# A macaron layer on one core: front and experts in one block, and the attention in the same block as the second feed-forward

**Profile.** How to read it: one execution, slowest core, us unless ns; L and a number is a source line. 1 busy time by engine, 2 the same in 40 slices (tenths; PEclk the granted TensorE clock), 3 DMA queues, 4 the chain that set the end, 5 groups by cost and what they waited for, 6 DMA issues and landing times. The chain is left out here.

```text
span 1637.1 us, 23879 instructions
## 1 busy us (share of the span) xinstructions
PE 1478.5 (90%) x8434; PEld 1238.1 (76%) x8436; DVE 1104.7 (67%) x2094; ACT 1026.2 (63%) x2046; POOL 783.6 (48%) x655
## 2 busy tenths in 40 slices
PE   5999969999994799999999999895999969998996
PEld 4877758888883678877887887773887749887885
DVE  4659858887681466766766665664559857886684
ACT  5861538887682476666666666654763427886684
POOL 0114226756753775565556655420113234757664
PEclk9999989999996899999999999997999989999998
DMA  7736479999984101111111111015654558999994
GB/s 277 227 127 210 116 245 294 291 294 270 259 212 92 39 27 65 35 44 52 39 40 65 39 40 40 26 39 220 223 180 146 155 182 239 295 290 253 266 274 65
DMA packets 113205, 257.60 MB, mean 157 GB/s; under 512 B 21216, under 2 KB 22176, under 8 KB 112832
## 3 DMA queue, kind: packets, MB, share of 16 engines
q1 hardware_dynamic: 90560, 204.16, 38.1%
q0 software_dynamic: 22528, 51.92, 15.2%
HBM read 187.27 MB, written 68.76 MB: 156 GB/s over the span
## 5 line engine op out<-in xcount | busy, mean ns | idle before, releaser
L987 DVE TENSOR_TENSOR e_w_lo<-e_raw,e_w_hi 128x1024 fp32r<-128x1024 f32 x192 | 233.8, 1219 | 33.6 <-ACT e_w_hi L923 30.1
L1488 POOL TENSOR_SCALAR t_prob<-t_prob,t_inv 128x128 f32<-128x128 f32 (+7 forms) x128 | 112.0, 875 | 221.4 <-DVE t_inv L1393 221.4
L923 ACT ACTIVATE e_w_hi<-e_raw 128x1024 fp32r<-128x1024 f32 x192 | 202.3, 1055 | 21.1 <-PEq L273 21.1
L899 POOL DMA_INDIRECT e_xg<-htab,slots x128 | 157.3, 1229 | 94.1 <-ACT e_y L952 38.2
L1061 PE MATMUL e_ps_gate<-e_xt,e_w_hi 128*128 128x384 f32 x512 | 164.6, 384 | 0.0
L357 POOL TENSOR_SCALAR d_inter<-d_inter 128x512 f32<-128x512 f32 x32 | 26.4, 826 | 269.5 <-DVE d_inter L521 269.4
L1061 PE MATMUL e_ps_up<-e_xt,e_w_hi 128*128 128x384 f32 x512 | 151.6, 361 | 0.0
L906 POOL DMA_INDIRECT out<-e_y,slots x64 | 105.3, 1646 | 77.3 <-DMA out<-e_y,slots 59.9
L1288 ACT ACTIVATE t_prob<-a_wide,t_neg_max,a_q_scale 128x128 f32<-128x128 f32 (+7 forms) x128 | 106.5, 832 | 53.7 <-DVE t_neg_max L1387 53.4
L906 POOL DMA_INDIRECT x_after_ffn<-e_y,slots x64 | 103.5, 1617 | 76.6 <-DMA x_after_ffn<-e_y,slots 61.6
L1062 PE MATMUL e_ps_gate<-e_xt,e_w_lo 128*128 128x192 f32 x512 | 132.9, 260 | 0.0
(11 more groups left out here) (218 smaller groups left out, 4466.6 us busy)
## 6 DMA issues: line engine op xcount, KB each, us to landing
e_raw<-in_w_experts SPq DMA_DIRECT2D x192, 512.0 KB
htab<-d_h SPq DMA_DIRECT2D x16, 1024.0 KB, 5.1
d_x<-in_x SPq DMA_DIRECT2D x16, 512.0 KB, 7.1
d_xs<-in_x SPq DMA_DIRECT2D x32, 256.0 KB, 3.5
x_after_ffn<-d_xs SPq DMA_DIRECT2D x32, 256.0 KB, 3.2
q_x<-x_after_ffn SPq DMA_DIRECT2D x32, 256.0 KB, 3.0
t_res<-x_after_ffn SPq DMA_DIRECT2D x32, 256.0 KB, 2.6
x_after_attention<-t_res SPq DMA_DIRECT2D x32, 256.0 KB, 2.0
```

Of the source, the lines that this page charges most:

```text
L899: pool.indirect_dma_start(xg[e % GATHERED][q][:, :], None, htab, row).then_inc(gathered[e % GATHERED], 16)
L923: act.activation(third(w_hi[e % 2], c), third(raw[e % 3], c), ACT.Copy).then_inc(hi_ready, 1)
L987: dve.tensor_tensor(third(w_lo[e % 2], c), third(raw[e % 3], c), third(w_hi[e % 2], c).bitcast(F32), ALU.subtract).then_inc(lo_ready, 1)
L1488: pool.tensor_scalar(prob[:, u, 0:width(i)], prob[:, u, 0:width(i)], inv[:, u:u + 1], 1.0, ALU.mult, ALU.mult).then_inc(p_ready, 1)
```

**Old kernel.**

| what | us |
| --- | --- |
| time of the kernel, median of 3 | 1647.26 (1637.87 to 1650.64) |
| the profiled execution's own time | 1639.03 |
| its span | 1637.1 |
| TensorE busy | 1478.5 (90%) |
| VectorE busy | 1104.7 (67%) |
| ScalarE busy | 1026.2 (63%) |
| GpSimd busy | 783.6 (48%) |
| DMA, mean rate over the span | 157 GB/s |

**Computes.**

```python
x = x + 0.5 * _L0_ffn_ref(_layernorm(x), ...)
x = x + _L0_attn_ref(_layernorm(x), ...)
x = x + 0.5 * _L0_ffn_ref(_layernorm(x), ...)

def _L0_ffn_ref(x, ...):
    scores = sqrt(softplus(h @ gate_w.T))
    topk_idx = top_k(scores + bias, 6)            # weights: scores, summed to 1, times 1.5
    xb = zeros((E, CAP + 1, H)).at[eid, pos].set(h_rep)
    yb = (silu(xb @ w_gate) * (xb @ w_up)) @ w_down
    routed = (yb[eid, pos] * w_slot).sum over the six
    shared = clip(silu(h @ sg.T) * (h @ su.T), -10, 10) @ sd.T
    return routed + shared

def _L0_attn_ref(x, ...):                         # 4 heads of 128, one key and value head
    q, k = rope(rmsnorm(x @ wq) * gq), rope(rmsnorm(x @ wk) * gk)
    return softmax(causal(q @ k.T * 128 ** -0.5)) @ (x @ wv) @ wo
```

**Patch.** The front and the experts of a layer are put in one block, and the attention shares its block with the second front and its experts. In place of the ends of blocks there are waits on semaphores: the gathers wait for `slots`, for the stored rows and weights; ScalarE's first weight split waits for the last up product of the shared expert; the load of the third expert's weights waits for that product and for the gather of the second expert; the first down product of the experts waits for the last output of the shared expert. The gathered rows `xg` are allocated last. The rows and norms of the front move to a class `Normed` with fixed places in the memory; in the second layer its groups 0 and 1 are loaded in the attention after the store of its tile 20, their norms are taken in steps 24 to 28 of 32, and group 0 is normalised in step 30. The semaphores of the first layer are cleared by GpSimd in two parts, one behind the last scatter of the first experts, one at the head of the attention, no longer between the blocks.

Indentation is left out of this diff.

```diff
+class Normed:
...
+    def load_x(self, sp, g):
+        if g >= 2:
+            sp.wait_ge(self.h_ready, g - 1)
+        group = self.src[g * GTOK:(g + 1) * GTOK, :].rearrange("(j p) d -> p j d", p=P)
+        for m in range(2):
+            sp.dma_start(self.x[g % 2][:, 2 * m:2 * m + 2, :], group[:, 2 * m:2 * m + 2, :]).then_inc(self.x_loaded[g % 2][m], 16)
...
-def front(nc, a, k, n, src, acc, accs, htab, slots, staged, raw, xs, w_loaded, y_stored):
+def front(nc, block, a, k, n, normed, acc, accs, htab, slots, staged, raw, xs, w_loaded, y_stored):
...
-with nc.Block(no_gpsimd_drain=True) as block:
...
-load_x(0)
+if n == 0:
+    normed.load_x(sp, 0)
...
-load_x(1)
+if n == 0:
+    normed.load_x(sp, 1)
 sp.dma_start(raw_shared[:, :], a["w_shared"]).then_inc(setup_shared, 16)
...
+else:
+    pool.wait_ge(normed.attended, B * NQ)
 pool.memset(no_slots[:, :], 0.0).then_inc(zeroed, 1)
...
-root(0)
-normalise(0)
-root(1)
 if n == 0:
+    normed.root(act, 0)
+    normed.normalise(act, 0)
+    normed.root(act, 1)
...
-take_stats(0)
-invert(0)
-take_stats(1)
+if n == 0:
+    normed.take_stats(dve, 0)
+    normed.invert(dve, 0)
+    normed.take_stats(dve, 1)
...
-def routed_experts(nc, a, k, n, htab, acc, slots, raw, xs, w_loaded, y_stored):
+def routed_experts(nc, block, a, k, n, htab, acc, slots, raw, xs, w_loaded, y_stored, done):
...
-with nc.Block(no_gpsimd_drain=True) as block:
...
+sp.wait_ge(done.dense, FB * G)
+sp.wait_ge(gathered[1], 32)
 for c in range(3):
     load_weights(2, c)
...
+pool.wait_ge(done.slots, 1)
+pool.wait_ge(done.weights, 16)
+for u in range(2):
+    pool.wait_ge(done.rows[u], 16 * (G // 2))
+if n == 0:
+    pool.wait_ge(done.dumps, 16 * 3)
 for e in range(GATHERED):
     gather(e)
...
     scatter(e)
+if n == 0:
+    nc.clear_and_free_semaphores(done.spent)
+    k.ffn_semaphores = [one for one in k.ffn_semaphores if one not in done.spent]
 pool.wait_ge(added, 32 * E)
...
+act.wait_ge(done.dense, FB * G)
 split(0, 0)
...
     gate_up(e)
+    if e == 1:
+        pe.wait_ge(done.outputs, NT)
     if e:
         down(e - 1)
...
-def attention(nc, a, k, src, dst):
+def attention(nc, within, a, k, src, dst, normed, spent):
...
-nc.clear_and_free_semaphores(k.ffn_semaphores)
-k.ffn_semaphores = []
+normed.attended = y_done
+block = within.enter_context(nc.Block(no_gpsimd_drain=True))
...
     if a_tile(T + 2):
         load_res(T + 2)
+    if T == 20:
+        normed.load_x(sp, 0)
+        normed.load_x(sp, 1)
...
     if T % 2 == 0:
         roots(T)
+    if T == 28:
+        normed.root(act, 0)
+        normed.root(act, 1)
+    if T == 30:
+        normed.normalise(act, 0)
...
+    for u in range(2):
+        if T == (24, 26)[u]:
+            normed.take_stats(dve, u)
     for m in range(H):
+        if T == 28 and m >= 2:
+            normed.invert(dve, m - 2)
...
 def _(pool):
+    nc.clear_and_free_semaphores(spent)
...
-ffn(0, a["x"], x1)
-attention(nc, a, k, x1, x2)
-ffn(1, x2, out)
+with nc.Block(no_gpsimd_drain=True) as block:
+    ffn(0, block, Normed(nc, k, 0, a["x"]), x1)
+spent, k.ffn_semaphores = k.ffn_semaphores, []
+normed = Normed(nc, k, 1, x2)
+with ExitStack() as within:
+    block = attention(nc, within, a, k, x1, x2, normed, spent)
+    ffn(1, block, normed, out)
```

More of the change, by code:

```diff
@@ L168, in front @@
         full = 4 * NT * E
[L170 to L174, removed]
+        in_work = lambda name, shape, dt, at: nc.alloc_sbuf_tensor_at(f"{name}{n}", shape, dt, offset=WORK_AT + at)
+        h, h_ready, h_stored, t_ready = normed.h, normed.h_ready, normed.h_stored, normed.t_ready
         t1, t2, t3, t4, t5, score = (in_work(f"r_{name}_", wide, F32, i * full)
@@ new lines, in _, with store_h, load_xs, store_y @@
+        @block.sync
+        def _(sp):
+            def store_h(g):
+                sp.wait_ge(h_ready, g + 1)
+                sp.dma_start(group(htab, g)[:, :, 0:D], h[g % 2][:, :, :]).then_inc(h_stored[g % 2], 16)
+            def load_xs(i):
+                if i >= XS:
+                    sp.wait_ge(y_stored[i % XS], 16 * (i // XS))
+                sp.dma_start(xs[i % XS][:, :], tile(normed.src, i)).then_inc(xs_loaded[i % XS], 16)
+            def store_y(i):
+                sp.wait_ge(y_done, i + 1)
+                sp.dma_start(tile(acc, i), xs[i % XS][:, :]).then_inc(y_stored[i % XS], 16)
+                if 0 <= i - 1 and i - 1 + XS < NT:
+                    load_xs(i - 1 + XS)
+            def dense(kind, g, b):
+                if kind == "down":
+                    store_y(4 * g + 2 * b)
+                    store_y(4 * g + 2 * b + 1)
+            spot = at_spots(SP_AT, dense)
+            if n == 0:
+                for dst, from_ in ((raw_router[:, :, :], a["router_w"]), (k.ident[:, :], a["ident"])):
+                    sp.dma_start(dst, from_).then_inc(setup_small, 16)
+            if n == 0:
+                normed.load_x(sp, 0)
+                for dst, from_ in ((raw_causal[:, :], a["causal"]), (raw_upto[:, :], a["upto"])):
+                    sp.dma_start(dst, from_).then_inc(setup_small, 16)
+            if n == 0:
+                normed.load_x(sp, 1)
+            sp.dma_start(raw_shared[:, :], a["w_shared"]).then_inc(setup_shared, 16)
+            for dst, from_ in ((raw_a[:, :, :], a["iota_a"]), (raw_b[:, :, :], a["iota_b"]), (bias[:, :], a["bias"]),
+                               (seg[:, :, :], a["seg"]), (part_id[:, :], a["part_id"]),
+                               (dump[:, :], a["dump"])):
+                sp.dma_start(dst, from_).then_inc(loaded, 16)
+            if n == 0:
+                sp.wait_ge(setup_zeroed, 1)
+                sp.dma_start(htab[DUMP:ROWS, :], zeros[:, :]).then_inc(setup_dumps, 16)
+                for one in accs:
+                    sp.dma_start(one[DUMP:ROWS, :], zeros[:, 0:D]).then_inc(setup_dumps, 16)
+            for g in range(G):
+                store_h(g)
+                if g + 2 < G:
+                    normed.load_x(sp, g + 2)
+                if g == 0:
+                    for i in range(XS):
+                        load_xs(i)
+                spot()
+            sp.wait_ge(up_ready, FB * 3 + FB)
+            for dst, from_ in ((diag[:, :, :], a["diag"]), (to_slot[:, :, :], a["to_slot"]),
+                               (own_group[:, :], a["own_group"])):
+                sp.dma_start(dst, from_).then_inc(tail_loaded, 16)
+            spot()
+            for u in range(2):
+                sp.wait_ge(up_ready, FB * (PLACES - 2 + u) + FB)
+                for c in range(3):
+                    part = slice(c * THIRD, (c + 1) * THIRD)
+                    sp.dma_start(raw[u][:, part], a["w_experts"][u, :, part]).then_inc(w_loaded[u][c], 16)
+                spot()
+            sp.wait_ge(w_done, 1)
+            with nc.allow_non_contiguous_dma(reason="32 weights behind each row of tokens"):
+                sp.dma_start(htab[0:TOK, D:ROW].rearrange("(t p) e -> p t e", p=P), t1[:, :, :]).then_inc(w_stored, 16)
+            spot()
+            for u in range(2):
+                sp.wait_ge(h_stored[u], 16 * (G // 2))
+            sp.wait_ge(w_stored, 16)
+            if n == 0:
+                sp.wait_ge(setup_dumps, 16 * (1 + len(accs)))
@@ new lines, in _, with turn, router, fold_logits @@
+        @block.tensor
+        def _(pe):
+            def turn(g, c):
+                pe.wait_ge(h_ready, g + 1)
+                if 4 * g + c >= 2:
+                    pe.wait_ge(t_lo, 4 * g + c - 1)
+                for j in range(GT):
+                    got = pe.transpose(ps_t[c % 2][:, j * P:(j + 1) * P], h[g % 2][:, j, c * P:(c + 1) * P],
+                                       k.ident[:, :])
+                got.then_inc(t_ready, 1)
+            def router(g):
+                pe.wait_ge(t_lo, 4 * g + 4)
+                if g:
+                    pe.wait_ge(lg_out, g)
+                elif n == 0:
+                    pe.wait_ge(setup_lo, 1)
+                at = place_of_group(g)
+                for c in range(KB):
+                    for part, ht in enumerate((ht_hi, ht_lo)):
+                        got = pe.matmul(ps_lg[0:3 * E, :], k.router[:, c, :, :].rearrange("p s e -> p (s e)"),
+                                        ht[at][:, c, :], start=(c == 0 and part == 0),
+                                        stop=(c == KB - 1 and part == 1))
+                got.then_inc(lg_ready, 1)
+            def fold_logits(g):
+                pe.wait_ge(lg_out, g + 1)
+                if g:
+                    pe.wait_ge(lg_taken, g)
+                for j in range(GT):
+                    got = pe.matmul(ps_fold[:, j * E:(j + 1) * E], lg_t[:, j * P:(j + 1) * P], k.fold[:, :],
+                                    start=True, stop=True)
+                got.then_inc(lg_turned, 1)
+            def gate_or_up(bank, col, at):
+                for c in range(KB):
+                    got = split_products(pe, bank[:, :], (gu_hi[:, c, col:col + P], gu_lo[:, c, col:col + P]),
```

(284 more changed lines are left out.)

1804 lines of the change are left out of this document (735 added, 1069 removed).

**Outcome.** The edit saved 1.1% of the run time.

| what | us |
| --- | --- |
| time of the changed kernel, median | 1628.01 (lowest 1622.35) |
| the profiled execution's own time | 1628.87 |
| its span | 1626.6 (1637.1 before) |
| TensorE busy | 1474.5, 91% (1478.5 before) |
| VectorE busy | 1106.5, 68% |

The kernel became 1.1% faster: the ratio is 0.9892 with an interval of 0.9845 to 0.994, so 10 to 26 us of 1648.95. (One disturbed execution on each side is left out of the ratio; the medians still hold it.) Timed again in five rounds, the ratio was 0.9873 (0.9822 to 0.9924), 1619.29 against 1641.98 us. No engine's busy time changed by as much as 1%; what went is idle time.

A forecast was written before the change was run, and what follows sets the result against it. The prediction took TensorE to bound the stages next to the change, with idle time at three seams to remove. Its terms, 17 + 9 + 3 - 2 = 27 us, gave 1620 us, with a range of 1608 to 1634.

The forecast's parts named there:

- TensorE bounds the stages next to the change.: In the first layer's experts TensorE was taken as the bound, busy 20.00 of 20 us, with DMA close behind at 0.92.
- The sum.: Whole kernel: 17 us front to experts, 9 attention to second front, 3 half clock, minus 2 for norms, giving 27 us.
- the seams' terms: Less TensorE idle: 8 to 9 us at each front-to-experts seam, 17 in all, and 9 us from attention to second front.
- The gathers go about 5 us earlier.: Front to experts: without the barrier the first gather waits only for the slots, going about 5 us earlier; first gate near 224.
- The shared weights set the start of the second front.: Attention to second front: shared weights set the start, loading about 2 us earlier without 2 MB of rows ahead; gain 9 us.
- A shorter idle was to cost 3 us less of the half clock behind it.: After the seams: shorter TensorE idle should cost less of the half clock that follows, some 3 us in all.
- The norms in the attention cost 2 us.: Inside the attention: norms take about 6 us of VectorE and 3.5 us of ScalarE, mostly in slack, costing 2 us.
- The strongest way to end slower: Experts: DMA sets the pace, held-back third weights delay every expert, norms delay softmax; about 1655 us; slower by over 1%: 0.04.

**Why the prediction was right in its direction, and where it failed.**

The forecast was 1620 us; the kernel took 1628.01, and 1619.29 in a second, longer measurement. The main cause of the gain is that TensorE no longer idles at three seams between the parts of the kernel: they became 7.8, 9.7 and 9.1 us shorter, as the trace shows. The main cause of the rest, why 18 to 21 us came through and not 27, lies by the traces in the first experts, where a chain of scatters and not TensorE sets the pace; the times alone (10 to 26 us, and 12 to 29) don't exclude 25.

- **"TensorE bounds the stages next to the change." This step failed.** It was read from one window at the head of the experts, where TensorE was busy 20.00 of 20 us; at that point it still lives on five gathered experts. Over the whole stage GpSimd sends the scatters, the DMAs that add an expert's rows to the output. Each waits for the one before to land, that is, to be written, and this chain takes 8.45 us an expert in the kernel before, where TensorE needs 8.0 to 8.2. With the scatters of odd experts put into a second buffer, so that each waits for the last but one, with bytes and engine work as they were, the kernel before fell from 1640.36 to 1602.15 us. An engine that is full at the start of a stage need not be what ends it.
- **The sum.** Seams of 17 us (front to experts, twice) and 9 us (attention to second front) were forecast, and the trace shows 16.9 and 9.7. In the kernel as changed the first experts gave the first of them back: 9.7 us ahead at their first silu, 3.0 us behind at the attention's first load. With the chain relieved in both kernels, by the second buffer or by a third fewer weight bytes, the change brings 25.6 and 25.4 us. So the seams' terms were right, and one of the two experts stages turned the first of them into a longer wait for scatters: 80.5 us and not 61.6 (83.6 in a second trace of the changed kernel; of the kernel before there is one). What makes its landings later there was only argued, not tried: the first experts also load the attention's weights, 2.6 MB, and in the changed kernel the weight loads and those fall closer to the first scatters, so that the DMA moves 343 GB/s from 240 to 260 us where it moved 293 at the same point of the stage, from 250 to 270. That bears on the head of the stage: the first six steps of the chain took 59.5 us and not 54.1. Another 7 us were lost behind them, and for those no run shows a cause.
- **The gathers go about 5 us earlier.** They went 7.0 us earlier, since the front's last steps also came 1.9 us sooner, and TensorE had the first rows 5.2 us behind the issue, not 8.9. The load of the third expert's weights, which now waits for the second gather, started at 221.36 and not 218.69; ScalarE's weight splits have 0.0 us of idle time before them in the first experts, so nobody waited for it.
- **The shared weights set the start of the second front.** Right: TensorE's wait of 8.76 us there ends with them. They are loaded 3.0 us behind the last residual, not 5.2, and ScalarE has them 6.9 us after the issue.
- **A shorter idle was to cost 3 us less of the half clock behind it. This term failed too.** In the second front the half clock only moved. Before, the transposes and the router ran at it while the shared weights came (granted 0.52 from 1133.0 to 1143.6), and the dense products began at 1.00; now those run early, at 1.00 (1124 to 1131 us), TensorE idles 8.76 us, and the first 5.5 us of dense products get 0.55, near 1.2 of the 2.4 GHz. The windows ahead of the dense products and from their start, first of the kernel before and then of the changed one (columns: busy us of TensorE, its weight loads, VectorE, ScalarE and GpSimd, clock, DMA share, GB/s):

```profile
1133.00:1143.60 10.60, 7.70 (x24) 5.05 (x24) 6.40 (x9) 7.88 (x12) 0.00 (x0) 0.52 1.05 389
1143.60:1149.00 5.40, 5.31 (x31) 4.66 (x32) 3.18 (x11) 4.22 (x8) 0.00 (x0) 1.00 0.84 272
```

```profile
1123.90:1139.50 15.60, 4.37 (x25) 2.86 (x24) 6.70 (x7) 6.20 (x9) 0.18 (x1) 0.83 0.77 258
1139.50:1145.00 5.50, 5.49 (x16) 4.39 (x17) 2.74 (x7) 4.56 (x6) 0.00 (x0) 0.55 1.05 394
```

  From the first dense product to the slots took 186.2 us before, 188.3 after and 185.6 in a second execution, so what it cost is about 2 us at most. At the head of the experts the clock was 0.65 over ten microseconds before and 0.67 after.
- **The norms in the attention cost 2 us.** From its first load to its last residual the attention grew from 600.0 to 602.6 us (603.0 in a second execution), and with the norms taken out of it again it was 600.0; in the kernels with two buffers the difference was 0.1 us. So 0 to 2.9 us, no more than the 600.0 to 603.7 us over which the four traces without these norms spread.
- **The strongest way to end slower** was that full DMA engines set the experts' pace and hold up the weights. The first half has truth in it: with a third fewer weight bytes the kernel before took 1609.93 us and not 1640.36. But it acts through the landing of the scatters, not through the weights, and not by throughput: with the second buffer and all the bytes the DMA share stayed at 0.99 and the stage ran at TensorE's pace.

With the attention and the second front in blocks of their own again, and just the two merges of front and experts left, the ratio to the kernel before was 0.9942 (0.9908 to 0.9976): 9.5 us (4 to 15) of the 17 that its two seams show.

The Trainium skill's page "DMA: Bandwidth & Descriptors", section "Issuing engines are not separate DMA queues", says that DMAs begun by ScalarE, SyncE or GpSimd run on the same 16 DMA engines and interleave. The trace agrees: SyncE's weight loads alone, cut by a third, shortened GpSimd's waits for its scatters from 80.5 to 49.6 us. The same page's section "Rules for kernel authors" has an accumulating DMA wait for the semaphore of an earlier one on the same bytes; that is the wait that makes the chain, and with a second buffer each scatter still has it, for the last one on its own buffer. No run here shows a sum lost.

**What to carry to other kernels.**

Before a gap ahead of a stage is counted as a gain, look at what ends the last wait of that stage, in its second half and not at its head; a producer with a few buffers of lead hides the slower chain for as long as the buffers last. In this chain of accumulating DMAs the landing time was part of the pace, and the weight loads stretched it; in such a case try alternating between two destinations, to be added up later, before cutting work elsewhere (the adding up was not tried or paid for here, nor another order of gathers and scatters in GpSimd's queue). When a start that waits is moved ahead, see which work now falls into the time of the low clock.

**What was not expected of the hardware.**

Scatters that have to wait for each other cost far more than the DMA share says. At the end of the changed kernel's first experts, with no weights left to load and a DMA share of 0.35 (500 to 510 us), a pair of scatters follows the one before in 6.8 us, with a wait of 3.6 (start, duration, operation, idle before):

```profile
501.70 1.42 POOL L931 DMA_INDIRECT x_after_ffn<-e_y,slots  x1 [3.63 <-DMA x_after_ffn<-e_y,slots]
503.42 1.42 POOL L931 DMA_INDIRECT x_after_ffn<-e_y,slots  x1 [0.30 <-issue]
508.48 1.42 POOL L931 DMA_INDIRECT x_after_ffn<-e_y,slots  x1 [3.64 <-DMA x_after_ffn<-e_y,slots]
```

The line of landing times for the same scatters over the whole stage, amid the loads, least, middle and most:

```profile
DMA to landing us min/median/max: 4.2/6.5/8.6
```

From 500 us on, without the loads, it was 4.2 us; amid them the middle is 6.5, and 6.0 with a third fewer weight bytes. With two pairs in flight a landing took longer still, 8.0 in the middle, and the stage ran faster all the same, at TensorE's pace.
